# A two-layer graph transformer with a residual and a layer norm: the head stage with centred weights and late statistics, 32-row products for the node lines, and a front taken in halves

## The edit

It has four parts.

- Head stage: the head weights are multiplied once by a centring matrix (identity minus 1/128), and the blended rows are transposed and multiplied at once, without waiting for their mean and deviation. DVE multiplies the products by the reciprocal deviation and adds the input; the bias has been added to all inputs in one operation (`inputs_shifted`). The products with the identity and with the ones row are gone. There are four result buffers in place of two, and the order of the work on PE, ACT and DVE is another.
- Node lines, in both layers: the products with the relations' matrices are 32 rows by 256 columns in place of 64 by 512, eight for each tile in place of four. Keys and values of one pair of heads share a bank; ACT and DVE each copy two of the four banks, and one semaphore says that all eight products are there.
- Front: the slots' rows come in 8 loads in place of 2, and the nodes' numbers and places are worked out in two halves.
- Small moves in the front: ACT starts the weights' loads after the edges' destinations are in, and DVE writes the chunk's column before the scan.

The diff without the declarations of semaphores and a few renamed waits, and with most unchanged lines left out:

```diff
@@ -62,7 +63,7 @@
-ROWS_PE = 64
+ROWS_PE = 32
 PAIR = ROWS_PE // HS
@@ -295,15 +300,16 @@
         mixed = big_arena.take([BT, HID])
-        halves = [big_arena.take([BT, 6]) for _ in range(2)]
-        moments = [big_arena.take([BT, 2]) for _ in range(2)]
-        roots = [big_arena.take([BT]) for _ in range(2)]
+        halves = [big_arena.take([BT, 6]) for _ in range(3)]
+        moments = [big_arena.take([BT, 2]) for _ in range(3)]
+        roots = [big_arena.take([BT]) for _ in range(3)]
         big_arena.used = 0
         x_again = big_arena.take([TILES_N, HID])
-        current = [big_arena.take([BT, HID]) for _ in range(2)]
-        result = [big_arena.take([BT, HID]) for _ in range(2)]
+        blend = [big_arena.take([BT, HID]) for _ in range(2)]
+        added = big_arena.take([BT, HID])
+        result = [big_arena.take([BT, HID]) for _ in range(RESULTS)]
         head_t = big_arena.take([BN])
-        bias_row = big_arena.take([HID])
+        head_w = big_arena.take([HID])
         assert big_arena.used <= at_rest
@@ -472,8 +478,15 @@
-        def related_at(k):
-            return ps[:, 4 + 2 * k:6 + 2 * k, :].rearrange("p g (r d) -> p g r d", d=ROWS_PE)
+
+
+        def related_at(part):
+            return ps[:, 4 + 2 * part:6 + 2 * part, :].rearrange("p g (r d) -> p g r d", d=ROWS_PE)
+
+        def lines_at(j, part):
+            width = 2 * ROWS_PE
+            return (table_rows[j].rearrange("p r (k c) -> p (r k) c", k=2)[:, :, part * width:(part + 1) * width]
+                    .rearrange("p r (g d) -> p g r d", d=ROWS_PE))
@@ -514,8 +527,9 @@
             slot_rows = x_slots.rearrange("(t p) c -> p t c", p=P)
-            sp.dma_start(emb_all[:, 0:BT, :], slot_rows[:, 0:BT, :]).then_inc(s_emb_in[0], 16)
-            sp.dma_start(emb_all[:, BT:TILES_N, :], slot_rows[:, BT:TILES_N, :]).then_inc(s_emb_in[1], 16)
+            for b in range(NBATCH):
+                tiles = slice(b * BT, (b + 1) * BT)
+                sp.dma_start(emb_all[:, tiles, :], slot_rows[:, tiles, :]).then_inc(s_emb_in[b], 16)
@@ -628,8 +642,8 @@
             sp.dma_start(x_again, slot_rows[:, :, 0:HID]).then_inc(s_xa, 16)
-            for u in range(2):
-                sp.wait_ge(s_out[u], 16 * BT * (NBATCH // 2))
+            for u in range(RESULTS):
+                sp.wait_ge(s_out[u], 16 * BT * (NBATCH // RESULTS))
@@ -677,11 +691,9 @@
                                         in_=edge_places.rearrange("(k e) c -> k (e c)", e=CHUNK),
-                                        in_offset=bass.IndirectOffsetOnAxis(ap=emb_all[:, t, HID + 1:HID + 2].bitcast(I32), axis=0)).then_inc(s_place_in, 16)
+                                        in_offset=bass.IndirectOffsetOnAxis(ap=emb_all[:, t, HID + 1:HID + 2].bitcast(I32), axis=0)).then_inc(s_place_in[t // HALF_N], 16)
...
             def first_nodes_stored():
-                for b in range(2):
-                    pool.wait_ge(s_emb_in[b], 16)
                 pool.wait_ge(s_marks_out, 16)
@@ -690,14 +702,16 @@
                 for t in range(TILES_N):
-                    if t == 12:
-                        pool.wait_ge(s_slot_node, 1)
+                    if t % BT == 0:
+                        pool.wait_ge(s_emb_in[t // BT], 16)
                     marks_gathered(t)
-                    more_lines(t >= 12 and t % 3 == 2)
-                more_lines(2)
-                pool.wait_ge(s_place, 1)
+                    if t == HALF_N:
+                        pool.wait_ge(s_slot_node, 2)
+                    more_lines(t >= HALF_N and t % 2)
                 pool.wait_ge(s_pad_out, 16 * PADS)
                 for t in range(TILES_N):
+                    if t % HALF_N == 0:
+                        pool.wait_ge(s_place, t // HALF_N + 1)
                     query_stored(0, t)
@@ -722,7 +736,7 @@
                     pool.indirect_dma_start(out=out, out_offset=bass.IndirectOffsetOnAxis(ap=slot_node[:, t:t + 1], axis=0),
-                                            in_=result[b % 2][:, j, :], in_offset=None, bounds_check=NODES - 1, oob_is_err=False).then_inc(s_out[b % 2], 16)
+                                            in_=result[b % RESULTS][:, j, :], in_offset=None, bounds_check=NODES - 1, oob_is_err=False).then_inc(s_out[b % RESULTS], 16)
@@ -805,6 +819,8 @@
                 n = l * NBATCH + b
+                if l == 0:
+                    pe.wait_ge(s_emb_in[b], 16)
                 if l > 0:
@@ -839,28 +855,26 @@
                 n = l * NBATCH + b
                 if j == 0:
                     pe.wait_ge(s_kvc, n + 1)
-                for k, (ready, copied) in enumerate(((s_tk, s_tkc), (s_tv, s_tvc))):
-                    if n * BT + j > 0:
-                        pe.wait_ge(copied, n * BT + j)
-                    for group in range(P // ROWS_PE):
-                        rows = slice(group * ROWS_PE, (group + 1) * ROWS_PE)
-                        mm = pe.matmul(bank(4 + 2 * k + group, P, 0, RELS * ROWS_PE), kv_t[b % 2][rows, k, j * P:(j + 1) * P],
-                                       rel_mats[rows, k, :, :].rearrange("p r d -> p (r d)"), start=True, stop=True)
-                    mm.then_inc(ready, 1)
+                if n * BT + j > 0:
+                    pe.wait_ge(s_lca, n * BT + j)
+                    pe.wait_ge(s_lcd, n * BT + j)
+                for k in range(2):
+                    for pair in range(P // ROWS_PE):
+                        rows = slice(pair * ROWS_PE, (pair + 1) * ROWS_PE)
+                        at = bank(4 + pair, P, 0, 2 * RELS * ROWS_PE).rearrange("p (r k d) -> p r k d", k=2, d=ROWS_PE)[:, :, k, :]
+                        mm = pe.matmul(at, kv_t[b % 2][rows, k, j * P:(j + 1) * P], rel_mats[rows, k, :, :], start=True, stop=True)
+                mm.then_inc(s_lr, 1)
...
             def first_nodes_stage():
                 pe.wait_ge(s_rel, 2)
                 pe.wait_ge(s_weights_in, 16 * NODE_LOADS)
                 pe.wait_ge(s_chunk, 1)
                 pe.wait_ge(s_slot, 1)
-                pe.wait_ge(s_emb_in[0], 16)
                 embedded(0, 0)
                 typed(0, 0)
                 flipped(0, 0)
                 pe.wait_ge(s_codes, 1)
                 for b in range(NBATCH):
-                    if b == 0:
-                        pe.wait_ge(s_emb_in[1], 16)
                     if b + 1 < NBATCH:
                         embedded(0, b + 1)
                     related(0, b, 0)
@@ -906,33 +920,30 @@
                 o = LAYERS - 1
                 pe.wait_ge(s_late_in, 16 * 4 * LAYERS)
                 pe.wait_ge(s_sums, START + UNITS * GROUPS * LAYERS)
-                pe.wait_ge(s_head, 2)
+                pe.wait_ge(s_head, 3)
                 pe.matmul(bank(7, P, 0, HID), shift_cols[:, :], wff[:, :], start=True, stop=False)
-                pe.matmul(bank(7, P, 0, HID), ones[0:1, :], bff_row[0:1, :], start=False, stop=True).then_inc(s_bias, 1)
-                for b in range(2):
-                    aggregates(o, b)
-                    outputs(o, b)
+                pe.matmul(bank(7, P, 0, HID), ones[0:1, :], bff_row[0:1, :], start=False, stop=True)
+                pe.matmul(bank(7, P, HID, 2 * HID), center[:, :], wff_gain[:, :], start=True, stop=True).then_inc(s_bias, 1)
+                aggregates(o, 0)
+                outputs(o, 0)
+                aggregates(o, 1)
                 for b in range(NBATCH):
-                    pe.wait_ge(s_emb, o * NBATCH + b + 1)
+                    if b + 1 < NBATCH:
+                        outputs(o, b + 1)
+                    pe.wait_ge(s_yu, o * NBATCH + b + 1)
                     if b > 0:
                         pe.wait_ge(s_htc, b)
-                    transposed(current[b % 2], s_ht, 6)
+                    transposed(blend[b % 2], s_ht, 6)
+                    pe.wait_ge(s_htc, b + 1)
+                    if b == 0:
+                        pe.wait_ge(s_hwc, 1)
+                    if b > 1:
+                        pe.wait_ge(s_hu, b - 1)
+                    for j in range(BT):
+                        mm = pe.matmul(bank(4 + b % 2, P, j * HID, (j + 1) * HID), head_t[:, j * P:(j + 1) * P], head_w, start=True, stop=True)
+                    mm.then_inc(s_hy, 1)
                     if b + 2 < NBATCH:
                         aggregates(o, b + 2)
-                    pe.wait_ge(s_htc, b + 1)
-                    if b == 0:
-                        pe.wait_ge(s_xa, 16)
-                        pe.wait_ge(s_biasc, 1)
-                    if b > 1:
-                        pe.wait_ge(s_res, b - 1)
-                    for j in range(BT):
-                        at = bank(4 + b % 2, P, j * HID, (j + 1) * HID)
-                        pe.matmul(at, head_t[:, j * P:(j + 1) * P], wff_gain[:, :], start=True, stop=False)
-                        pe.matmul(at, ident[:, :], x_again[:, b * BT + j, :], start=False, stop=False)
-                        mm = pe.matmul(at, ones[0:1, :], bias_row[0:1, :], start=False, stop=True)
-                    mm.then_inc(s_hy, 1)
```

(199 more changed lines are left out.)

## What the kernel has to compute

```python
def gt_layer(x, src, dst, ntype, etype, Wk, Wq, Wv, Wa, pri, Watt, Wmsg, skip, g, b):
    k = typed_linear(x, ntype, Wk); q = typed_linear(x, ntype, Wq); v = typed_linear(x, ntype, Wv)   # by node type
    kw = rel_apply(k[src], etype, Watt)                    # by head and relation, 16 x 16 each
    a = (kw * q[dst]).sum(-1) * pri[:, etype].T / SQRT_D
    alpha = segment_softmax(a, dst)
    m = rel_apply(v[src], etype, Wmsg)
    agg = segment_sum(alpha[..., None] * m, dst)
    out = silu(typed_linear(agg, ntype, Wa))
    al = sigmoid(skip[ntype])[:, None]
    out = out * al + x * (1.0 - al)
    return (out - mean(out)) / sqrt(var(out) + EPS) * g + b

emb = x
for l in range(2):
    emb = gt_layer(emb, ...)
return layernorm(x + emb @ Wff + bff)
```

## Baseline

| what | before |
|---|---|
| median of 3 runs | 2633.87 us |
| lowest and highest | 2630.26, 2635.32 us |
| the profiled execution's own time | 2634.8 us |
| its span in the profile | 2632.9 us |
| granted TensorE clock, mean share | 0.717 |
| busy: POOL, PE, DVE, ACT | 1791.2, 1690.7, 1634.4, 964.7 us |

### Profiler output for the unedited kernel

The page is one execution under the profiler, slowest core; times in us unless marked ns, Lnnn a source line. Parts: engine busy times, 40 slices in busy tenths (PEclk is TensorE's granted clock), DMA queues, the critical chain, the costliest instruction groups (busy, mean ns, idle before and its releaser), DMA issues.

```text
span 2632.9 us, 44222 instructions
## 1 busy us (share of the span) xinstructions
PE 1690.7 (64%) x9043; PEld 1391.4 (53%) x9043; DVE 1634.4 (62%) x4059; ACT 964.7 (37%) x1604; POOL 1791.2 (68%) x1865
## 2 busy tenths in 40 slices
PE   1655466766676666667578366766766667676575
PEld 0432455655565555556444255655665556566454
DVE  6243666766667676766355576676667667666443
ACT  0333333434334433433355343343434434343231
POOL 4646677777777777777434777777777777777443
PEclk9988676776667667766699677676667767666655
DMA  5755788888888888887255698888888888887410
GB/s 141 214 199 203 216 250 241 241 255 243 241 249 244 251 237 245 248 241 207 68 207 206 192 264 243 240 253 243 242 242 257 241 245 247 249 250 227 130 30 14
DMA packets 622698, 569.81 MB, mean 216 GB/s; under 512 B 92749, under 2 KB 548765, under 8 KB 616102
## 3 DMA queue, kind: packets, MB, share of 16 engines
q0 software_dynamic: 91520, 269.32, 34.5%
q1 hardware_dynamic: 274866, 165.48, 21.9%
q10 hardware_dynamic: 256064, 132.72, 17.4%
HBM read 390.90 MB, written 191.20 MB: 221 GB/s over the span
## 4 chain that ended last, share of the span: by engine, by line
POOL 41%; issue 19%; PE 19%; DMA 7%; DVE 4%; SPq 3%; ACT 3%; ACTq 1%; POOLq 1%; DVEq 0%
POOL big L716 40%; PE ps L990 7%; DMA big<-line_table,slot_idx 5%; PE ps L847 4%; PE ps L827 2%; PE ps L944 1%; PE ps L779 1%; SPq L585 1%; PE ps L802 1%; DVE big L1596 1%; PE ps L932 1%; PE ps L930 1%; SPq L584 1%; PE ps L835 1%; DVE big L1642 1%
## 5 line engine op out<-in xcount | busy, mean ns | idle before, releaser
L716 POOL DMA_INDIRECT big<-line_table,slot_idx x1568 | 1507.3, 961 | 497.5 <-issue 463.4
L990 PE MATMUL ps<-big 128*128 128x136 f32 x3136 | 591.6, 371 | 306.1 <-DVE big L1642 260.9
L990 PEld LDWEIGHTS ps<-big 128*128 128x128 f32 x3136 | 573.9, 276 | 331.3 <-issue 331.3
L944 PE MATMUL ps<-big,small 128*128 128x128 f32 x3136 | 584.8, 346 | 128.0 <-DMA big<-q_table 75.6
L944 PEld LDWEIGHTS ps<-big,small 128*128 128x128 f32 x3136 | 510.2, 247 | 150.2 <-issue 115.4
L1596 DVE TENSOR_TENSOR big<-big,ps 128x512 f32<-128x512 f32 x392 | 268.0, 684 | 458.2 <-DMA big<-line_table,slot_idx 412.7
L1217 ACT ACTIVATE small<-ps 128x408 f32<-128x408 f32 x588 | 264.3, 471 | 684.8 <-PE ps L990 658.8
L1598 DVE TENSOR_REDUCE small<-big 128x32 f32<-128x512 f32 x392 | 268.9, 686 | 13.5
L1173 ACT ACTIVATE small<-small,part_minus 128x1024 f32<-128x1024 bf16 x196 | 223.7, 1141 | 118.2 <-ACT small L1203 62.5
L1642 DVE TENSOR_TENSOR big<-big,ps 128x512 f32<-128x512 f32 x392 | 242.2, 680 | 7.5 <-ACT small L1197 7.5
L1587 DVE TENSOR_TENSOR big<-iota_row,cols 128x512 f32<-128x512 f32 x392 | 246.4, 691 | 0.1
(11 more groups left out here) (223 smaller groups left out, 1642.4 us busy)
## 6 DMA issues: line engine op xcount, KB each, us to landing
big<-q_table SPq DMA_DIRECT2D x1274, 64.0 KB
row_table<-small ACTq DMA_DIRECT2D x196, 408.0 KB
small<-rel_rows SPq DMA_DIRECT2D x98, 512.0 KB
row_table<-small ACTq DMA_DIRECT2D x98, 272.0 KB
big<-line_table,slot_idx POOLq DMA_INDIRECT x1568
big<-q_table ACTq DMA_DIRECT2D x294, 64.0 KB
small<-reset_rows SPq DMA_DIRECT2D x196, 64.0 KB
small<-small SPq DMA_DIRECT2D x196, 8.5 KB
```

The source lines that it names most:

```text
L716: pool.indirect_dma_start(out=lines[:, e.b, t, :], out_offset=None, in_=line_table, in_offset=bass.IndirectOffsetOnAxis(ap=slot_idx[e.b][: ...
L944: mm = pe.matmul(bank(j % 2, P, t % QT * P, (t % QT + 1) * P), spread[:, t, :], window[e.u][:, t, :], start=True, stop=True)
L990: mm = pe.matmul(bank(2 + (UNITS * e.r + unit) % BANKS, P, at, at + SUMS), hot[e.u][:, t, :], lines[:, e.b, t, AT_SUMS:LINE], start=True, ...
```

## Forecast, written ahead of the run

The prediction saw no single limit in the kernel, with PE's chain of waits bounding the head stage until VectorE takes over; 2633.9 - 35 (head) - 12 (layer 1) - 12 (front) gave about 2575 us, range 2550 to 2606.

## On the chip

The edit saved 2.2% of the run time.

| what | before | changed |
|---|---|---|
| median | 2634.57 us | 2574.99 us |
| lowest and highest of 4 runs | 2630.26, 2635.32 us | 2572.27, 2577.41 us |
| ratio, with its 95% interval | | 0.978 [0.9764, 0.9796] |
| span of the profiled execution | 2632.9 us | 2575.0 us |

The account below looks back on a forecast made before the run.

Parts of the forecast that it names:

- The whole sum: All stages: 2633.9 - 35 (head stage) - 12 (layer 1) - 12 (front), about 2575 us; edge stages keep their time.
- -38 us for seven batches: Head stage: with VectorE as the limit a batch saves about 5.4 us, seven times, 38 us.
- the addition of the bias to all inputs: Head stage: a cost against the gain, eight times an operation of 512 elements at 684 ns, 5.5 us.
- -3 us for the last batch: Head stage: the last batch, counted apart from the other seven, saves about 3 us.
- The products' share: Head stage: twelve products take 6.35 us of a batch's 15.1 us chain; four stay, so about 4.2 us leave.
- VectorE becomes the limit: Head stage: VectorE's work stays at 7.7 us a batch, 9.7 us with waits, and then bounds the batch.
- 9.7 us a batch: Head stage: estimate of VectorE's time for a batch, 7.7 us of work plus its waits.
- Taking the deviation out of the way to the transpose: Head stage: the deviation, with its table load on ACT, leaves the way from blend to transpose; no size of its own.
- 32-row products do run side by side: Node lines: if 32-row products overlap in fours, a tile's eight take 1.0 to 1.4 us, not 1.99.
- The strongest rival: Node lines: no overlap, 3.1 us more for each of 64 tiles, 198 us, about 2790 us; slower overall had chance 0.04.
- 1.5 us off each of eight batches: Layer 1's node lines: shorter products, less some loss to waiting for the whole copy, save 12 us in all.
- 12 were forecast: Front: shorter node lines, and work in halves taking some of the 13 us of placing off the chain, save 12 us.

## Afterwards

### Why the forecast came out, and which of its steps didn't

**Main cause.** The kernel got 59.6 us faster (2634.57 to 2574.99 us), and 38.3 us of that came from the head stage, where eight of twelve small products of each batch left TensorE's queue. With these eight left out of the old kernel and nothing else changed, the head stage fell from 180.6 to 145.2 us; the changed kernel has 142.3 us. With eight products of the same kind put back into the changed kernel it rose to 173.6 us. TensorE ran at its 1.2 GHz level for nearly all batches of the stage (granted clock 0.50 to 0.62 before, 0.50 to 0.59 after, over 20 us each), and the chain of waits shows its products one behind the other: each one added delays the transposes and outputs that ScalarE waits for.

**The whole sum** was 2575 us (-35 in the head stage, -12 in layer 1's node stage, -12 in the front). The stages gave -38.3, -5.5 and -14.2 us. The direction holds; that the total was hit to less than 1 us is luck, since the misses cancelled. They cancel within the head stage too. Its forecast was -38 us for seven batches, +5.5 us for the addition of the bias to all inputs and -3 us for the last batch.

From the first blend's transposes to the last one's the seven batches took 98.9 us (2506.50 to 2605.40) and now take 65.5 us (2483.82 to 2549.31), -33.4 us, as two of the old ones were short (11.4 and 12.0 us). The way from the edge stage's last gather to the first blend's transposes, on which the forecast had nothing, gave -3.1 us, and what follows the last ones -1.8 us. The addition cost the stage next to nothing: it took 4.39 us, but TensorE waited 0.27 us for what stands behind it on VectorE (2487.14 to 2487.41 us).

**The products' share was too small.** The forecast had the twelve products at 6.35 us of the chain and took two thirds, 4.2 us a batch. That span began at the first one-row products and left out the head product and the identity product ahead of them; the transposes had ended at 2523.57 us and the products ran to 2530.97 us, 7.4 us. Four take 1.9 us, so 5.5 us leave a batch. A batch of the old kernel without the eight fell from 15.1 us to between 10.0 and 10.4 us.

**"VectorE becomes the limit" was wrong**, and that its 9.7 us a batch came true (9.6 us) is luck. VectorE worked 7.1 of those 9.6 us and waited 2.0 us in a row for ScalarE. The batch is set by a ring: blend transposes, copy, gate with its table load (1.28 us), roots with theirs (1.28 us), copy of the next aggregates, outputs (3.1 us), blend transposes. With the roots turned into plain copies, and so both loads gone, a batch took 9.0 us: TensorE's own order then closes the ring, and VectorE still waited 1.3 us. The Trainium skill, page "ScalarE: Activation LUTs", section "What ACT_TABLE_LOAD costs", gives about 1283 ns for the load and with the drain about 2.66 us for a switch of sets. The load of 1283 ns is what the trace shows. The 2.66 us are not: from the end of the copy ahead (2504.31 us) to the start of the gate (2505.62 us) a switch takes 1.31 us in the changed kernel. Two switches taken out of a batch gave back 0.6 us, since other work came to stand in their place.

**Taking the deviation out of the way to the transpose** was counted as part of the gain. It gave little: all that the head stage changed beside the number of products, the order, the buffers and the late statistics together, came to 2.9 us (145.2 to 142.3) with four products a batch and to 7.0 us (180.6 to 173.6) with twelve. The root left the path from blend to transpose, but the gate of the next batch waits for that transpose's copy, and the outputs wait for the root that stands ahead of their copy on ScalarE; so a ring of nearly the same length stayed.

**32-row products do run side by side.** A tile's eight took 1.15 us (forecast 1.0 to 1.4) in place of 1.99 us for four of 64 rows. Each of a tile's 16 instructions takes 374 to 478 ns, some 6 us together, so they overlap. The changed kernel's products of two tiles:

```profile
L865 PE MATMUL ps<-rel_mats,kv_t x32: 374/374/478, 1332.0 to 1335.4; 32*128 32x256 f32 x32
```

The strongest rival, that these products don't overlap and a tile takes 3.9 us, fell with that. (It was put at about 2790 us; its own terms, 2634 - 35 + 198, make 2797.) The Trainium skill, page "TensorE: Matmul & The Clock Gate", section "Measured speedup vs the span model", gives 3.07 times for four row tiles of 32 rows and 512 columns; here 2 x 64 rows by 512 to 4 x 32 rows by 256 gave 1.73 times, in float32. That is another comparison, as the old products already ran two side by side (eight instructions of 589 to 694 ns within 1.99 us). Busy time of these products fell from 137.4 to 86.2 us over both layers.

**But layer 1 gave 5.5 us, not 12.** The forecast took 1.5 us off each of eight batches. Two early batches got 2.1 us shorter each (20.35 to 18.2), but not all did. From the products of the stage's first tile to those of its fourth last, seven batches, it was 129.8 us (1312.71 to 1442.52) and is now 121.0 us (1297.45 to 1418.44), 1.3 us less a batch. From there to the first gather of the edge stage it was 18.5 us and is now 21.7 us: 3.2 us are lost again at the end. In the last tiles TensorE has nothing but these products: each tile waits until both copies of the one before are done, 1.5 us of idleness, and in the last four the products take 2.12 us, at a granted clock of 0.50. One of the changed kernel's windows near the stage's end (us, PE, PEld, DVE, ACT, POOL busy, clock, DMA share, GB/s), and then the old kernel's window over the stage's end:

```profile
1420.00:1430.00 10.00, 5.51 (x48) 3.40 (x44) 3.67 (x3) 3.07 (x3) 5.15 (x7) 0.50 0.35 132
```

```profile
1433.00:1457.00 24.00, 16.71 (x75) 6.44 (x73) 11.23 (x14) 10.88 (x11) 14.81 (x15) 0.93 0.38 143
```

The old order, in which keys and values had banks and waits of their own, kept TensorE busy between the copies (16.71 of 24 us at 0.93). With short further products filling the gaps in the last batch the new order's tile took 2.64 us in place of 3.59. The clock then stayed up to the stage's last tile, where it fell to half over the last three or four tiles in all four other runs with the new lines; that idling lowers the clock here rests on this one run against four.

**The front gave 14.2 us where 12 were forecast, by a shorter placing on the chain that starts earlier.** That size is rough: three more traces of kernels with the new front have 231.3 to 234.1 us in place of 229.2, a gain of 9 to 12 us. VectorE's placing stood in the chain of waits from 139.13 to 152.19 us, and now its second half alone does, from 132.72 to 140.38 us. Of these 11.8 us 5.4 come from the placing's length (13.06 to 7.66 us) and 6.4 from its earlier start; which part of the front's change moved the start was not tested alone. From there to the last tile's copy the two kernels take the same, 80.0 us before (152.2 to 232.2) and 80.1 us after (140.4 to 220.5): a batch is 0.8 us shorter (14.45 for 15.26 us), and slow tiles at the start and the end of that stretch give it back. With the new lines alone the front was 4.0 us shorter.

### What to carry to other kernels

Count every instruction of the queue that a ring passes through, from the end of what stands ahead of the group to its last one; small products that add a bias or a residual into PSUM are cheap only where TensorE isn't in the ring, and DVE can often take them into an operation that it must do anyhow. When the work on one engine shrinks, don't name the busiest other engine as the next limit, but follow the ring of waits that is left. And when products get shorter but their buffers are shared by all of a tile, look at the end of the stage, where no other work fills the waits.

### What was not expected of the hardware

- An instruction of a product with a single row (475 ns on average) took as long as one of 128 rows (485 ns for those with the head weights, 408 ns for those with the identity), nearly all at the half clock, so that adding one bias row cost as much as a full product. The old kernel's groups by line and shape from 2480 us to the end show it:

```profile
L930 PE MATMUL ps<-wff_gain,big 128*128 128x128 f32 x64 | 24.5, 485 | 1.4 <-ACT big L1154 1.4
L932 PE MATMUL ps<-big,ones 1*128 1x128 f32 x64 | 24.1, 475 | 0.0
```

- The bias addition over 4096 elements from PSUM and SBUF took 4.39 us, 1.07 ns an element, where operations of 512 elements took 684 ns, 1.34 ns an element.
- The head stage of the old kernel once had a granted clock of 0.62 over 20 us, and a batch there took 11.4 us in place of 15.1 us. With the new lines alone that did not happen, and its head stage took 184.7 us in place of 180.6 us though its code there was the same.
